# The values' products of two key tiles, taken together at every even tile

### What does this kernel compute?

```python
q = (x @ Wq + bq).reshape(n, H, C)          # H = 4 heads, C = 32
k = (x @ Wk + bk).reshape(n, H, C)
v = (x @ Wv + bv).reshape(n, H, C)
attn = jnp.einsum('nhc,mhc->hnm', q, k) / np.float32(np.sqrt(C))
mask = adj == 0.0
neg = jnp.where(mask[None], -jnp.inf, attn)
m = jnp.max(neg, axis=-1, keepdims=True)
...
e = jnp.where(mask[None], 0.0, jnp.exp(neg - ...))
denom = jnp.sum(e, axis=-1, keepdims=True)
alpha = e / jnp.where(denom == 0.0, 1.0, denom)
out = jnp.einsum('hnm,mhc->hnc', alpha, v)
```

### Which lines change?

At every even tile, the products of the two tiles before are taken one behind the other, and at odd tiles none are. At the first tile of a chunk, they are those of the last two tiles of the chunk before. After the last chunk, its last two tiles follow.

```diff
@@ -1186,16 +1186,16 @@
                         score(c, t, 2)
                         sides(items[2:3])
                         score(c, t, 3)
-                        if t > 0:
-                            sum_values(c, t - 1)
-                        elif c > 0:
-                            sum_values(c - 1, NT - 1)
+                        if t % 2 == 0 and (c > 0 or t > 0):
+                            for before in (2, 1):
+                                sum_values(c if t > 0 else c - 1, (t - before) % NT)
                         sides(items[3:5])
                         if c > 0 and t == COUNT_AT:
                             count(c - 1)
                             gate_parts(c - 1)
                         sides(items[5:])
-                sum_values(NC - 1, NT - 1)
+                for t in (NT - 2, NT - 1):
+                    sum_values(NC - 1, t)
                 side(("xr", NC - 1))
```

### What did one profiled run look like?

The page is one execution under the profiler, slowest core; times in us unless marked ns, Lnnn a source line. Parts: engine busy times, 40 slices in busy tenths (PEclk is TensorE's granted clock), DMA queues, the critical chain, the costliest instruction groups (busy, mean ns, idle before and its releaser), DMA issues. The chain is left out here.

```text
span 3005.1 us, 38374 instructions
## 1 busy us (share of the span) xinstructions
PE 2846.2 (95%) x12864; PEld 1857.3 (62%) x12864; DVE 2487.9 (83%) x3691; ACT 1719.4 (57%) x1869; POOL 1602.7 (53%) x999
## 2 busy tenths in 40 slices
PE   8999999999999999989998788999999999999998
PEld 6778777877887776767886444444444444444433
DVE  6898887888888886878898897978687868787967
ACT  5676676666666665656665314545454545555554
POOL 3455554556564452435554304767676767676720
PEclk9999999999999999999999778999999999999998
DMA  9999999899997886868998446989898989898951
GB/s 378 348 353 330 340 353 325 329 344 351 339 356 270 313 326 230 291 213 325 358 364 293 147 130 185 240 220 237 217 237 214 233 203 242 217 230 218 229 120 43
DMA packets 173868, 803.23 MB, mean 267 GB/s; under 512 B 18288, under 2 KB 24176, under 8 KB 108144
## 3 DMA queue, kind: packets, MB, share of 16 engines
q1 hardware_dynamic: 139296, 681.63, 64.0%
q0 software_dynamic: 32256, 117.45, 19.6%
q10 hardware_dynamic: 2128, 1.78, 0.2%
HBM read 674.96 MB, written 2.10 MB: 225 GB/s over the span
## 5 line engine op out<-in xcount | busy, mean ns | idle before, releaser
L576 DVE TENSOR_TENSOR adj_lo<-raw,adj_hi 128x2048 fp32r<-128x2048 f32 x512 | 1201.8, 2368 | 232.8 <-ACT adj_hi L377 227.2
L377 ACT ACTIVATE adj_hi<-raw 128x2048 fp32r<-128x2048 f32 x512 | 978.8, 1916 | 478.2 <-DMA raw<-adj_t_dram 315.3
L1022 ACT ACTIVATE E<-psum 128x512 f32<-128x512 f32 x1024 | 577.2, 596 | 539.1 <-PE psum L1126 463.6
L927 POOL TENSOR_TENSOR E_pair<-E 128x1024 f32<-128x1024 f32 x224 | 576.6, 2585 | 221.7 <-ACT E L1022 130.7
L1261 DVE CUSTOM_DVE_ANT_0 masked<-psum,mask_q 128x512 bf16<-128x512 f32 x896 | 569.5, 684 | 83.0 <-PE psum L1093 80.4
L457 PE MATMUL psum<-adj_hi,x_hi 128*128 128x512 f32 x2048 | 589.0, 410 | 33.3 <-POOL x_lo L340 15.8
L1126 PE MATMUL psum<-Q,K 98*128 98x512 f32 x1024 | 577.2, 597 | 0.0
L464 PE MATMUL psum<-adj_lo,x_hi 128*128 128x512 f32 x2048 | 556.8, 394 | 17.2 <-DVE adj_lo L576 17.2
L460 PE MATMUL psum<-adj_hi,x_lo 128*128 128x512 f32 x2048 | 557.7, 395 | 1.9 <-issue 1.9
L457 PEld LDWEIGHTS psum<-adj_hi,x_hi 128*128 128x128 f32 x2048 | 387.8, 192 | 143.3 <-issue 44.0
L464 PEld LDWEIGHTS psum<-adj_lo,x_hi 128*128 128x128 f32 x2048 | 386.7, 190 | 107.8 <-DVE adj_lo L576 26.7
(11 more groups left out here) (153 smaller groups left out, 2128.2 us busy)
## 6 DMA issues: line engine op xcount, KB each, us to landing
raw<-adj_t_dram SPq DMA_DIRECT2D x448, 1024.0 KB, 6.9
E_sum<-E_pair POOLq DMA_DIRECT2D x224, 512.0 KB, 7.2
raw<-adj_dram SPq DMA_DIRECT2D x64, 1024.0 KB, 7.1
raw_q<-adj_dram SPq DMA_DIRECT2D x128, 512.0 KB, 6.1
raw_t<-adj_t_dram SPq DMA_DIRECT2D x128, 512.0 KB, 4.7
K<-E SPq DMA_DIRECT2D x96, 64.0 KB, 2.0
out_dram<-y SPq DMA_DIRECT2D x8, 256.0 KB, 3.0
w_sb<-weights_dram ACTq DMA_DIRECT2D x1, 960.0 KB, 8.8
```

What stands on the lines that cost most here:

```text
L377: act.activation(adj_hi[:, slot, :], raw[:, slot, :], ACT.Copy, **sums)\
L576: nc.vector.tensor_tensor(adj_lo[:, slot, :], raw[:, slot, :], adj_hi[:, slot, :].bitcast(F32), ALU.subtract)\
L927: pool.tensor_tensor(E_pair[:, q % 2, part_], E[:, q % 2, part_], E[:, 2 + q % 2, part_], ALU.add)\
L1022: act.activation(E[:, exp_slot(t), h * CHUNK:(h + 1) * CHUNK], bank(h % 2), ACT.Exp)\
```

### How fast was the old version?

| | before |
|---|---|
| time, median of three | 3002.82 us (3001.84 to 3016.27) |
| profiled execution | 3006.88 us, its span 3005.1 us |
| TensorE products busy | 2846.2 us, 95% of the span |
| VectorE busy | 2487.9 us, 83% |
| ScalarE busy | 1719.4 us, 57% |
| GpSimd busy | 1602.7 us, 53% |
| values' products, L1135, 2048 instructions | 274.4 us |
| scores L1126 and masks L1124, 1024 each | 577.2 and 408.8 us |

### Faster or slower?

The edit hardly moved the run time (+0.32%).

The changed kernel takes 3015.66 us (median of 20 runs, 3009.26 to 3024.12), the kernel before 3006.27 us in runs on the same chips. The ratio is 1.0032, with a 95% interval of 1.002 to 1.0044: slower, by about 9 us. The profiled execution of after has a span of 3020.8 us, against 3005.1 us; it took 3022.62 us, 7 us over the median. Of the 15.7 us between the two profiled executions, 11.9 us lie in the attention, from its first score on, and 3.8 us ahead of it, in code that is the same in both.

A forecast was written before the change was run, and what follows sets the result against it. TensorE was taken to set the pace in the attention's steady part, busy 289.76 of 300 us. Merging saves 17 to 28 us; less a few us for waits, about 19 us remain: 2984 us, range 2960 to 3010.

The forecast's parts named there:

- The saving on TensorE, 17 to 28 us: In the attention, merging each pair of values' blocks drops one entry and exit, saving 0.13 to 0.22 us, 128 times.
- the streaming of a block of eight instructions: Part of a values' block's 0.99 us on TensorE taken as streaming, about 0.86 us, leaving some 0.13 us filling and draining.
- The waits should not grow: In the attention, exponentials would still come two tiles ahead and VectorE's backlog would cover much of the longer block, about 1.9 us.
- a few us taken off: Allowance for odd tiles, where VectorE may hold TensorE back at five row-maximum products without a pause; about 19 us remain.
- VectorE's backlog of mask builds: In even tiles VectorE has four banks, 0.61 us each, and two mask builds, covering much of the longer block.
- the mask build of 1.13 us: One of two even-tile mask builds in one instance, 1.13 us and 0.68 us, counted in VectorE's backlog.
- The strongest way to the other side: VectorE, 80% busy, runs dry in the long block; 0.35 us lost per tile pair, about 3025 us; slower by over 0.5%: 0.18.

### Why was the prediction wrong?

The prediction was 2984 us, 19 us faster, range 2960 to 3010 us. The kernel got 9 us slower, 3015.66 us, a ratio of 1.0032; a change of less than 0.5% either way had been given 0.28.

**The main cause.** TensorE leaves the row-maximum products of the next chunk in four banks, and VectorE reads them. Once in a chunk, at tiles 11 and 12, VectorE starts the layer norm of the chunk before and reads none of the four for 3.8 us; 1.3 us of it are one instruction on four columns that stands until an addition of GpSimd ends (1.46 instead of 0.17 us). The values' block of tile 11 used to run in that pause. With it moved to tile 12, 2.54 us instead of 2.14 us passed from the start of TensorE's last product to that of the next, and the granted clock fell from 2.4 to 1.2 GHz at the end of the wait or within 1.2 us of it, in six of six chunks, against one of six before; the joined block, the products of two tiles one behind the other, ran in this stretch and took 3.57 us instead of 1.85 us. Tiles 10 to 13 lost 10.8 us over six chunks, and the shifted timing made tiles 14 to 17 lose another 14.8 us, which ate the gain of the other tiles. With the old order put back at tiles 11 and 12 alone the kernel took 3000.55 us, 0.9969 (0.9947 to 0.9991) of before, with no half clock in tiles 10 to 17. With the products moved at tiles 11, 12, 15 and 16 alone, in the old kernel, it took 3020.15 us, 1.0038 (1.0018 to 1.0058), and half clock accounts for about 13 us there, waits for 2 us, against 4 us of work saved.

**The saving on TensorE, 17 to 28 us: right.** A joined block holds the engine for 1.85 us, two single ones for 1.98 us, and one entry of 0.09 us goes; over the attention TensorE's work at full clock fell from 1039.8 to 1011.7 us, by 28 us. For the sum, 0.86 us had been taken as the streaming of a block of eight instructions; no row that was read showed this (two passes of 0.47 us would make 0.94 us), but the joined block does: its second eight add 1.85 less 0.99, 0.86 us. The Trainium skill has the reason on its page "TensorEngine Tiling (Array Packing)", Key Properties: "Changing tiling mode (not just tile) drains the TensorE". By that rule the cost is per entry and exit; the 0.13 us per join here agree.

**"The waits should not grow", a few us taken off: this step failed.** The waits grew from 92.8 to 117.2 us, by 24 us, and took back most of the saving. The steady part of a chunk was read, in which VectorE's backlog of mask builds does cover the long block. What was not asked is what the removed block had been covering. In chunks 1 to 6, what the steps of over 1.1 us between products took above their usual length grew from 23.5 to 41.8 us. This is in few places and not spread over the pairs: 13.1 us more at tile 15, 5.5 us at tile 8, 5.0 us at tile 31, 2.4 us at tile 12, while 9.9 us at tile 2 went. At tiles 8 and 15 an instruction of VectorE on four columns stood for 1.3 to 3.0 us, where alone it takes 0.17 us. At tile 31 it was ScalarE: the first scores of the next chunk wait for its exponentials (1.25 us from start to start in all six chunks), where the block of tile 31 used to run between. With GpSimd's additions cut, the waits at tiles 8 and 15 are gone and that at tile 31 stays (1.27 us).

**GpSimd was left out of the sum: an omission.** It was 53% busy and off the path. Yet instructions of VectorE stood until its pair addition ended: at tile 15, 2.90 us for four columns, ending 0.03 us after the addition, and each mask build of over 1.3 us ended 0.56 us after one (a mask build takes 0.69 us as a rule). One row that was read bore this sign: the mask build of 1.13 us began at 2204.63 us and ended 0.57 us after an addition of GpSimd. It was taken as VectorE's own work. With the additions cut to 16 columns in both kernels neither of the instructions on four columns that had stood took over 0.2 us, the wait at tile 12 fell to 0.71 us in the old order and 1.26 us in the new one, no half clock showed there, and the change brought 11.7 us (2970.10 to 2958.41 us). So moving TensorE's work also moved the instants at which VectorE meets GpSimd, and the sum couldn't hold that. The Trainium skill says on "SBUF — State Buffer", Who interferes with whom, that the second read interface of VectorE is shared with GpSimd and that whoever issues first has the shared ports for the whole instruction. The trace agrees on the blocking; but by its records VectorE's instruction at tile 15 began 0.21 us before the addition and still ended after it, so the record's start doesn't say who was first.

**The clock was not in the sum at all.** The row that was read showed 0.96, and this was taken as given. It was what turned a small gain into a loss: 28 us saved less 24 us of waits would have left 4 us, but 39.8 us of extra time at half clock became 55.5 us, and 36.6 us with tiles 11 and 12 put back. "TensorE: Matmul & The Clock Gate" of the Trainium skill, Part 1, names the two levels and that idleness brings the lower; the trace agrees, with mask products of 0.39 and 0.65 us.

**The strongest way to the other side: right side, wrong mechanism.** It was VectorE running dry in each long block, 0.35 us per pair, 3025 us. The loss came, but not by this. With GpSimd's additions cut the long blocks brought a gain, and in the old kernel with tiles 11, 12, 15 and 16 changed alone, the join at tile 16 gained 1.8 us over six chunks. The loss sits in few places and is large there, up to 3 us per chunk at one.

**What stays open.** With tiles 11 and 12 put back, 24 us of extra waits remain against 28 us of work saved; 6 us of them, net, are in long steps (more at tiles 8, 23 and 31, less at 2 and 12), the rest is not traced. With the additions of GpSimd cut, about 9 us still came back by the clock, mostly at the starts of the chunks, where stretches of half clock stand in every kernel; that was not traced either. And with the same uncovered wait but a single block behind it, the clock fell in all six chunks but the kernel took 3012.90 us, only 1.0018 (0.9999 to 1.0036) of before, since other tiles got faster; that was seen, not explained.

### What carries over to other kernels?

Before you move a block of work, look at what it runs beside, at the rare places of the loop too: a block that fills a wait costs nothing where it is, and all of its time elsewhere. Ask also whether the engine that is waited for is itself held up, as here for 1.3 of 3.8 us: an instruction that takes many times its usual length is the sign. Compare windows of equal work, stage by stage, and read the granted clock beside each: a wait that grew by 0.4 us cost 1.8 us per chunk here, most of it through the clock behind it. A change with a gain in the steady part may be worth keeping with an exception at one tile: here that turned 1.0032 into 0.9969.

### What did the runs show of the hardware?

- At the wait of tile 12, from the start of the last product to that of the next, 1.6 us were followed by half clock in 0 of 12 chunks (two kernels), 2.12 to 2.16 us in 1 of 6, and 2.53 to 2.58 us in 18 of 18 (three kernels). With GpSimd's additions cut, 0.71 and 1.26 us were followed by it in 0 of 12. The work before the wait differed a little too, so this is what these kernels did, and not a bound.
- Eight product instructions of 512 columns in four column groups, amid products on all columns, hold TensorE for 0.99 us and sixteen for 1.85 us at full clock, 3.57 us at half clock.
- An instruction of VectorE on four columns took 0.17 us alone and up to 3.04 us in the changed kernel beside a GpSimd addition of 2.7 us, ending 0.03 us after it; with the additions cut to 16 columns, 0.19 us at most. A mask build of 0.69 us took up to 3.60 us, and each long one ended 0.56 us after an addition.
